# Inverse standard deviations of a fused transformer kernel's last stage: a seed on ACT and Newton steps on DVE in place of a power on POOL

## The chip, the cores and the metric

One core of one Trainium2 chip. The kernel is one launch, and its time is the device time of the program in microseconds (us). It is written in Bass: each engine (PE for matmuls, DVE for vector work, ACT for activations, POOL for general work and indirect DMA, SP for plain DMA) has its own instruction list, runs it in order, and meets the others at semaphores. A `wait_ge` holds everything that stands behind it on its engine; a `drain` lets an instruction read what the one before it on the same engine wrote.

## The reference

Two layers over x, 32 sequences of 64 tokens with 128 features, each sublayer on a normalised x and added to it:

```
x = x + L0_xattn(layernorm(x), ctx)     # correlation attention by FFT, top 4 delays
x = x + L0_ffn(layernorm(x))            # 8 experts, 2 per token, capacity 512
x = x + L1_xattn(layernorm(x), ctx)     # one-head attention, masked; its result is layer-normed
x = x + L1_ffn(layernorm(x))            # 8 of 32 adapters summed to one 128x128 matrix
layernorm(v) = (v - mean(v)) / sqrt(var(v) + 1e-5)
```

The last stage of the kernel, which the change touches, does three things: it adds to x the two expert rows of every token (the end of `L0_ffn`), and does the whole of `L1_xattn` and `L1_ffn`. Three inverse standard deviations (var + eps) ** -0.5 per token are needed there: of x before the attention, of the attention's result, and of x before the adapters.

## The kernel before

The 2048 tokens lie in 16 tiles of 128 tokens (one token per partition); a group is two tiles (`PER = 2`), so there are 8 groups. Four stages follow one another: the first attention; the routing tables; the experts, which write their rows to `ybuf` in device memory; and the last stage. Every engine runs the last stage as a software pipeline written out by hand: `sweep(step, lag)` calls `step(j, k)` for k = 0, 1, ..., and in step k an engine works on group k (`on(k, 0)`), group k-1 (`on(k, 1)`), k-2 and k-3, each with a later part of the work.

- POOL, before the steps, issues the gathers of the first `AHEAD = 5` tiles. A gather (L566) is an indirect DMA of 128 rows from `ybuf` into `y_all`; there are two per tile, 32 in all. Then in step k it waits for `s_var3`, raises `ve3` to the power -0.5 into `rstd3` (L576), and issues the gathers of two more tiles. So one list holds both the fetching and the powers. Step 5 issues the last tile's.
- DVE in step k: waits for the gathers of group k and adds them to x with the gate's weights (L1397, L1403, then `s_x2`); waits for `s_rstd3_ok`, the powers of step k-1; evicts the scores of group k-1 with their `rstd3` (L1414) and the attention's output of group k-3 (L1421); takes the row maxima (L1428), the batch statistics of group k (L1431) and of group k-3 (L1434), and their aggregates (L1443); writes the output of group k-4 (L1450); and last writes the variances plus eps of all three kinds into `ve3` (L1458 to L1462, then `s_var3`).
- ACT in step k: squares of the attention's output of group k-2 (L745), copies of x's transposes and of x itself (L753, L755), the copy for group k-3 (L761), the exponentials of group k-1 (L767), the copy L774, and last the copy of the transposed weights `pT_g` (L780).
- PE in step k: transposes and scores of group k, transposes of group k-3, then of the softmax weights of group k-1 (L1065), the adapters' product (L1072), and the weighted values (L1080).

Only in step 0 no powers are waited for. From step 3 to step 7 `ve3` holds all three kinds, 128x6; in steps 0 and 1 one kind, 128x2, and in step 2 two kinds.

Of the kernel before, what the change touches and what calls it, by code (L numbers as in the profile page):

```python
# [19 lines left out]
I32 = mybir.dt.int32  # L20
# [4 lines left out]
P = 128  # L25
# [3 lines left out]
PER = 2  # L29
# [17 lines left out]
AHEAD = 5  # L47
# [34 lines left out]
def constants():  # L82
# [6 lines left out]
    small[:, 32:48] = -0.5  # L89
    small[:, 48:64] = 1 + np.arange(P)[:, None] + P * np.arange(TILES)[None, :]  # L90
# [8 lines left out]
def build(nc, x, ctx, mask, Wq0, bq0, Wk0, bk0, Wv0, bv0, Wo0, bo0, wg, w1, b1, w2, b2,  # L99
          Wq1, bq1, Wk1, bk1, Wv1, bv1, Wo1, bo1, g0, beta0, WA, bA, ids, weights, consts, out):  # L100
    es = ExitStack()
    with es:
# [25 lines left out]
        neghalf = small[:, 32:48]  # L128
        row_id = small[:, 48:64]
# [140 lines left out]
        ve3 = sb("ve3", [P, 3, PER])  # L270
# [112 lines left out]
        s_rstd3_ok = sem("s_rstd3_ok")  # L383
        s_x2 = sem("s_x2")
# [21 lines left out]
        g_in = [sem(f"s_gather{i}") for i in range(AHEAD + 1)]  # L406
# [13 lines left out]
        def sweep(step, lag):  # L420
            for j in range(GROUPS + lag):
                step(j, j)

# [63 lines left out]
        def _(pool):  # L487
# [76 lines left out]
            def gather(t):  # L564
                for k in range(2):
# [3 lines left out]
                                            ).then_inc(g_in[t % len(g_in)], 16)  # L569

            def step(j, k):
                if k < GROUPS + 3:
                    pool.wait_ge(s_var3, j + 1)
                    rows = slice(0 if k < GROUPS else 1 if k < GROUPS + 2 else 2,
                                 3 if k > 2 else 2 if k == 2 else 1)
# [10 lines left out]
            for j in range(GROUPS + 3):  # L586
                step(j, j)
# [3 lines left out]
        def _(act):  # L591
# [149 lines left out]
            def step(j, k):  # L741
# [34 lines left out]
                if on(k, 1):  # L776
# [3 lines left out]
                    act.activation(pT_g[:], bank[1][:, 0:GC], ACT.Copy).then_inc(s_pT_ev, 1)  # L780

# [310 lines left out]
        def _(v):  # L1092
# [299 lines left out]
            def step(j, k):  # L1392
                if on(k, 0):
                    for t in range(PER):
                        i = PER * j + t
                        v.wait_ge(g_in[i % len(g_in)], 32 * (i // len(g_in) + 1))
# [10 lines left out]
                if k > 0:  # L1407
                    v.wait_ge(s_rstd3_ok, j)
# [82 lines left out]
```

## Time and profile before

| | us |
|---|---|
| median of 3 runs | 238.71 |
| the runs | 235.74, 238.71, 239.23 |
| profiled execution, its time | 236.37 |
| its span | 234.5 |
| busy: PE, DVE, ACT, POOL | 183.5, 140.2, 114.7, 126.0 |
| first gather of the last stage starts | 162.65 |

The span is the trace's own time from the first to the last event of the profiled execution; the execution's time is 1.87 us more. Times in the trace count from the span's start. The last stage is its last 72 us. A row of the timeline gives start, duration, engine, line, operation, output and inputs with their shapes, and in brackets the idle time of the engine before it and what ended it. Where a row stands for two like instructions (x2) its duration is that of the pair.

### The profile page before, as it was taken

The numbers are of one execution on the slowest core, as the hardware profiler recorded it, in microseconds if no ns is written. First come the engines' busy times: TensorE is split into PE (matmuls) and PEld (weight loads), VectorE is DVE, ScalarE is ACT, GpSimd is POOL, SyncE is SP. The second block draws the span as 40 slices with busy tenths as digits, with TensorE's granted clock in tenths as the row PEclk, the third lists the DMA queues.
The fourth block names the chain that finished last, engine by engine and source line by source line (L and its number), as shares of the span: only waits on it lengthen the run. The fifth ranks groups of instructions, "written<-read, shape, count | busy, mean of one in ns | idle before, by whom it ended". The sixth has DMA issues, their size and how long they took to land.

```text
span 234.5 us, 4025 instructions
## 1 busy us (share of the span) xinstructions
PE 183.5 (78%) x1114; PEld 143.0 (61%) x1114; DVE 140.2 (60%) x574; ACT 114.7 (49%) x313; POOL 126.0 (54%) x136
## 2 busy tenths in 40 slices
PE   7658899998787869599999999990058776778750
PEld 2547799997776659366787667870045454555430
DVE  4667698989967873737675425101245578776750
ACT  2457888775344676645334543370013554455520
POOL 4205018888584557745877770002778888863220
PEclk9988999999998599889999999998555899999997
DMA  6939991111101002212212321011221112211010
GB/s 222 275 82 311 309 355 59 48 34 48 46 24 48 1 6 52 58 34 78 68 34 78 92 81 37 16 45 45 56 55 46 46 45 59 60 51 38 22 48 22
DMA packets 19769, 18.35 MB, mean 78 GB/s; under 512 B 2545, under 2 KB 16167, under 8 KB 19623
## 3 DMA queue, kind: packets, MB, share of 16 engines
q1 hardware_dynamic: 17370, 13.40, 18.8%
q0 software_dynamic: 2368, 4.73, 7.7%
q8 instruction: 8, 0.13, 0.2%
q14 instruction: 11, 0.08, 0.1%
q10 hardware_dynamic: 12, 0.00, 0.0%
HBM read 13.93 MB, written 4.19 MB: 77 GB/s over the span
## 4 chain that ended last, share of the span: by engine, by line
PE 40%; DVE 17%; POOL 17%; issue 10%; ACT 4%; DVEq 4%; SPq 4%; DMA 2%; POOLq 0%; ACTq 0%
PE bank L993 13%; POOL y_all L566 12%; PE bank L1003 12%; POOL rstd L576 4%; DVE h_g L1284 2%; DVE picked L1180 2%; PE bank L984 2%; SPq L442 1%; DVE sv_g L1187 1%; DVE top L1170 1%; PE bank L833 1%; PE bank L949 1%; DMA w_c<-in_L_ffn_weights 1%; PE bank L952 1%; PE bank L950 1%
## 5 line engine op out<-in xcount | busy, mean ns | idle before, releaser
L555 POOL DMA_INDIRECT xr_g<-expert_rows_in,row_of x32 | 38.5, 1204 | 17.5 <-PE bank L984 7.7
L566 POOL DMA_INDIRECT y_all<-expert_rows_out,from_slot x32 | 30.7, 961 | 31.5 <-DMA expert_rows_out<-y_g 22.7
L726 ACT ACTIVATE h_g<-bank,cols 128x512 f32<-128x512 f32 x32 | 22.0, 687 | 33.0 <-PE bank L993 33.0
L993 PE MATMUL bank<-xrT_g,w_g 128*128 128x512 f32 x64 | 30.6, 623 | 1.6 <-issue 1.6
L1003 PE MATMUL bank<-w_all,h_g 128*128 (+1 forms) x256 | 29.9, 275 | 0.0
L1003 PEld LDWEIGHTS bank<-w_all,h_g 128*128 128x128 f32 x256 | 29.3, 192 | 0.5 <-issue 0.5
L993 PEld LDWEIGHTS bank<-xrT_g,w_g 128*128 128x128 f32 x64 | 12.1, 200 | 14.4 <-issue 14.4
L576 POOL TENSOR_TENSOR rstd<-ve,cst 128x6 f32<-128x6 f32 (+2 forms) x11 | 12.1, 1096 | 13.9 <-DVE ve L1462 13.8
L1029 PE MATMUL bank<-cst,x_all 128*128 128x128 f32 x16 | 4.2, 351 | 15.4 <-DVE x_all L1403 15.4
L1397 DVE SCALAR_TENSOR_TENSOR x_all<-y_all,gate,x_all 128x128 f32<-128x128 f32 x16 | 5.7, 357 | 15.8 <-DMA y_all<-expert_rows_out,from_slot 15.8
L525 POOL TENSOR_SCALAR xh_g<-x_all,mv,rstd 128x128 f32<-128x128 f32 x16 | 13.3, 832 | 2.2 <-DMA expert_rows_in<-xh_g 1.5
L1382 DVE TENSOR_TENSOR y_g<-bank,b_b 128x512 f32<-128x512 f32 x8 | 5.5, 691 | 14.0 <-PE bank L1003 14.0
L1311 DVE COPY w_g<-w_all 128x512 f32<-128x512 f32 x8 | 3.4, 426 | 17.3 <-PE bank L993 17.3
L519 POOL TENSOR_TENSOR rstd<-ve,cst 128x2 f32<-128x2 f32 x8 | 5.7, 718 | 14.7 <-DVE ve L1232 14.7
L1029 PEld LDWEIGHTS bank<-cst,x_all 128*128 128x128 f32 x16 | 2.0, 164 | 18.2 <-issue 11.6
L753 ACT ACTIVATE x2T_g<-bank 128x256 f32<-128x256 f32 x8 | 3.1, 383 | 17.5 <-PE bank L1029 17.2
L502 POOL TENSOR_TENSOR rstd<-ve,cst 128x4 f32<-128x4 f32 (+1 forms) x3 | 3.7, 1231 | 12.6 <-DVE ve L1113 12.6
L1080 PE MATMUL bank<-vw_all,pT_g 128*128 128x256 f32 x32 | 9.7, 429 | 1.0 <-ACT pT_g L780 0.9
L833 PE MATMUL bank<-cst,qk_g 128*128 128x128 f32 x32 | 7.0, 300 | 3.9 <-DVE qk_g L1205 3.9
L745 ACT ACTIVATE square_g<-bank 128x128 f32<-128x128 f32 x16 | 4.3, 273 | 11.3 <-PE bank L1080 11.3
L601 ACT ACTIVATE xh_g<-x_all,nmr,rstd 128x128 f32<-128x128 f32 x16 | 6.9, 482 | 4.5 <-DVE nmr L1118 4.5
L536 POOL DMA_INDIRECT a_rows<-in_L_ffn_W,a_idx x8 | 7.9, 990 | 2.2 <-issue 2.2
(248 smaller groups left out, 505.1 us busy)
## 6 DMA issues: line engine op xcount, KB each, us to landing
w_all<-in_L_ffn_w SPq DMA_DIRECT2D x1, 2048.0 KB, 9.8
expert_rows_out<-y_g SPq DMA_DIRECT2D x8, 256.0 KB, 2.3
mask_i<-in_mask_Bx1xS_ik SPq DMA_DIRECT2D x1, 1024.0 KB, 8.2
expert_rows_in<-xh_g SPq DMA_DIRECT2D x8, 128.0 KB
out<-fin_g SPq DMA_DIRECT2D x8, 128.0 KB, 1.8
ctx_all<-in_ctx SPq DMA_DIRECT2D x1, 768.0 KB, 7.7
cst<-in_constants SPq DMA_DIRECT2D x1, 640.0 KB, 4.0
x_all<-in_x SPq DMA_DIRECT2D x2, 256.0 KB, 3.6
```

The source lines that it names most:

```text
L525: last = pool.tensor_scalar(xh2_g[:, t, :], x1_all[:, i, :], mv2[:, i, 0:1], rstd2[:, i:i + 1], ALU.subtract, ALU.mult)
L536: pool.indirect_dma_start(out=a_rows[:, i, :], out_offset=None, in_=WA.rearrange("a o d -> (a o) d"), in_offset=bass.IndirectOffsetOnAxis( ...
L555: pool.indirect_dma_start(out=xr_g[:, e % 2, c, :], out_offset=None, in_=xbuf, in_offset=bass.IndirectOffsetOnAxis(ap=row_of[:, e * SC + c ...
L566: pool.indirect_dma_start(out=y_all[:, t, k, :], out_offset=None, in_=ybuf, in_offset=bass.IndirectOffsetOnAxis(ap=from_slot[:, k, t:t + 1 ...
L576: pool.tensor_tensor(rstd3[:, rows, :], ve3[:, rows, :], neghalf[:, 0:3 * PER].rearrange("p (n t) -> p n t", n=3)[:, rows, :], ALU.pow).th ...
L601: last = act.activation(xh_g[:, t, :], x_all[:, bass.ds(PER * j + t, 1), :].rearrange("p a d -> p (a d)"), ACT.Identity, bias=nmr1[:, bass ...
L726: act.activation(h_g[:, c, :], bank[1 + c][:, :], ACT.Gelu, bias=cols36[:, bass.ds(HC * e + c, 1)]).then_inc(s_gelu, 1)
L833: pe.matmul(bank[3][:, t * P:(t + 1) * P], qk_g[:, t, 0, :], c1, start=True, stop=False)
L993: pe.matmul(bank[1 + c][:, :], w1_g[:, c * P:(c + 1) * P], xrT_g[:], start=True, stop=True).then_inc(s_f1, 1)
L1003: last = pe.matmul(bank[6][:, s * D:(s + 1) * D], h_g[:, c, s * P:(s + 1) * P], w2_all[:, bass.ds(e, 1), c, :].rearrange("p a d -> p (a d) ...
L1029: last = pe.transpose(bank[0][:, t * P:(t + 1) * P], x1_all[:, PER * j + t, :], ident)
L1080: last = pe.matmul(bank[4 + 2 * (k - 1 & 1)][:, 2 * t * D:2 * (t + 1) * D], pT_g[:, t * P:(t + 1) * P], vw_all[:, PER * (j - 1) + t, :, :] ...
```

## The change

In steps 0 to 5 the powers are no longer POOL's. ACT, at the end of its step k, waits for `s_var3`, reads `ve3` as 32-bit integers and computes `near3 = exp(scale * bits + bias)`, a first value from the float's exponent and mantissa bits. DVE, in step k+1, betters it twice by r' = r * (1.5 - 0.5 * v * r * r): two `squared`, two `times_variance`, two `nearer`, six small instructions, spread between its additions of the gathered rows and the batch statistics of group k, which are moved ahead of the wait for the scores. POOL issues all 32 gathers one after another and takes up the powers from step 6 on (`POW_FROM = 6`). `ve3` gets two halves by step, and the gathers get a semaphore for each tile. `near3`, `square3`, `half3`, `nearer3` lie in the space of `st1`, which is free by then.

```
+POW_FROM = 6
+SEED_SCALE = -0.5 * float(np.log(2.0)) / 2 ** 23
+SEED_BIAS = 0.5 * float(np.log(2.0)) * 126.957
...
 # POOL
-            def step(j, k):
-                if k < GROUPS + 3:
-                    pool.wait_ge(s_var3, j + 1)
...
-                    pool.tensor_tensor(rstd3[:, rows, :], ve3[:, rows, :],
-                                       neghalf[:, 0:3 * PER].rearrange("p (n t) -> p n t", n=3)[:, rows, :],
-                                       ALU.pow).then_inc(s_rstd3_ok, 1)
-                for t in range(PER * k + AHEAD, min(PER * k + AHEAD + PER, TILES)):
-                    gather(t)
-            for t in range(AHEAD):
+            for t in range(TILES):
                 gather(t)
+            for k in range(POW_FROM, GROUPS + 3):
+                rows = live_rows(k)
+                pool.wait_ge(s_var3, k + 1)
+                pool.tensor_tensor(rstd3[:, rows, :], ve3[:, k % 2, rows, :],
...
+                                   ALU.pow).then_inc(s_rstd3_ok, 1)
 # ACT, at the end of its step
                     act.activation(pT_g[:], bank[1][:, 0:GC], ACT.Copy).then_inc(s_pT_ev, 1)
+                if k < POW_FROM:
+                    rows = live_rows(k)
+                    act.wait_ge(s_var3, j + 1)
+                    act.activation(near3[:, rows, :], ve3[:, k % 2, rows, :].bitcast(I32), ACT.Exp,
+                                   bias=seed_bias, scale=SEED_SCALE).then_inc(s_near3, 1)
 # DVE
             def step(j, k):
+                near_by = 0 < k <= POW_FROM
+                rows = live_rows(k - 1)
+                half = (near3[:, rows, :], nearer3[:, rows, :], rstd3[:, rows, :])
+                def squared(n):
+                    if near_by:
+                        v.tensor_tensor(square3[:, rows, :], half[n], half[n], ALU.mult)
+                def times_variance():
+                    if near_by:
+                        v.scalar_tensor_tensor(out=half3[:, rows, :], in0=square3[:, rows, :], scalar=-0.5,
+                                               in1=ve3[:, (k - 1) % 2, rows, :], op0=ALU.mult, op1=ALU.mult)
+                def nearer(n):
+                    if near_by:
+                        v.scalar_tensor_tensor(out=half[n + 1], in0=half3[:, rows, :], scalar=1.5, in1=half[n],
+                                               op0=ALU.add, op1=ALU.mult)
                 if on(k, 0):
                     for t in range(PER):
...
-                    v.drain()
+                if near_by:
+                    v.wait_ge(s_near3, j)
+                squared(0)
+                if k <= POW_FROM:
+                    v.drain()
+                if on(k, 0):
+                    if k > POW_FROM:
+                        v.drain()
                     for t in range(PER):
...
                     last.then_inc(s_x2, 1)
-                if k > 0:
-                    v.wait_ge(s_rstd3_ok, j)
+                times_variance()
+                if on(k, 0):
+                    v.drain()
+                    for t in range(PER):
+                        v.bn_stats(st3[:, 0, t, :], x1_all[:, PER * j + t, :])
+                nearer(0)
+                if on(k, 0):
+                    v.drain()
+                    for t in range(PER):
+                        v.bn_aggr(mv3[:, 0, t, :], st3[:, 0, t, :])
+                squared(1)
+                if near_by:
+                    v.drain()
+                times_variance()
+                if near_by:
+                    v.drain()
+                nearer(1)
+                if near_by:
+                    v.drain()
+                if k > POW_FROM:
+                    v.wait_ge(s_rstd3_ok, j - POW_FROM)
                 if on(k, 1):
                     v.wait_ge(s_scr, j)
...
-                if on(k, 0):
-                    for t in range(PER):
-                        v.bn_stats(st3[:, 0, t, :], x1_all[:, PER * j + t, :])
```

## Rows read from the trace of the kernel before

**Rows 1.** Chain that ended last from 140 us on, share by line.
```profile
by line: POOL y_all L566 30.3%; issue 14.4%; PE bank L1003 11.3%; POOL rstd L576 10.5%; PE bank L993 7.7%; DMA expert_rows_out<-y_g 2.4%; DVE x_all L1421 2.0%; DVE fin_g L1450 1.5%; DVE nmax L1428 1.3%; DVE st L1434 1.3%; DVE mv L1443 1.3%;
```

**Rows 2.** Timeline of POOL in the last stage: start, duration, [idle before it].
```profile
173.89 0.94 POOL L566 DMA_INDIRECT y_all<-expert_rows_out,from_slot  x1 [0.31 <-issue]
174.85 0.76 POOL L576 TENSOR_TENSOR rstd<-ve,cst 128x2 f32<-128x2 f32 x1
...
205.11 1.36 POOL L576 TENSOR_TENSOR rstd<-ve,cst 128x6 f32<-128x6 f32 x1
...
210.42 1.38 POOL L576 TENSOR_TENSOR rstd<-ve,cst 128x6 f32<-128x6 f32 x1 [1.48 <-DVE ve L1462]
```

**Rows 3.** The tile that the gathers fill, from 160 us: one line, and landing.
```profile
L566 POOL DMA_INDIRECT y_all<-expert_rows_out,from_slot x32: 940/952/1008, 162.7 to 208.0; - x32
...
DMA to landing us min/median/max: 2.4/2.5/3.5
```

**Rows 4.** Timeline of DVE, steps 1 to 8: the score lines and step 1.
```profile
173.99 0.35 DVE L1397 SCALAR_TENSOR_TENSOR x_all<-y_all,gate,x_all 128x128 f32<-128x128 f32 x1 [2.26 <-DMA y_all<-expert_rows_out,from_slot]
174.41 0.61 DVE L1403 SCALAR_TENSOR_TENSOR x_all<-y_all,gate,x_all 128x128 f32<-128x128 f32 x2
175.65 0.61 DVE L1414 SCALAR_TENSOR_TENSOR sc_g<-bank,rstd,penalty 128x128 f32<-128x128 f32 x2 [0.62 <-POOL rstd L576]
...
181.39 0.61 DVE L1414 SCALAR_TENSOR_TENSOR sc_g<-bank,rstd,penalty 128x128 f32<-128x128 f32 x2 [0.61 <-POOL rstd L576]
...
187.45 0.61 DVE L1414 SCALAR_TENSOR_TENSOR sc_g<-bank,rstd,penalty 128x128 f32<-128x128 f32 x2 [1.00 <-POOL rstd L576]
...
206.50 0.61 DVE L1414 SCALAR_TENSOR_TENSOR sc_g<-bank,rstd,penalty 128x128 f32<-128x128 f32 x2 [0.98 <-POOL rstd L576]
...
211.87 0.60 DVE L1414 SCALAR_TENSOR_TENSOR sc_g<-bank,rstd,penalty 128x128 f32<-128x128 f32 x2
...
217.12 0.61 DVE L1414 SCALAR_TENSOR_TENSOR sc_g<-bank,rstd,penalty 128x128 f32<-128x128 f32 x2 [1.44 <-POOL rstd L576]
```

**Rows 5.** Timeline of DVE, the rest of steps 6 and 7.
```profile
208.06 0.47 DVE L1431 BATCH_NORM_STATS2 st<-x_all 128x6 f32<-128x128 f32 x2
...
208.84 0.14 DVE L1437 SCALAR_TENSOR_TENSOR eps<-psums 128x2 f32<-128x2 f32 x1
209.05 0.38 DVE L1443 BATCH_NORM_AGGREGATE mv<-st 128x2 f32<-128x6 f32 x4
...
210.17 0.16 DVE L1462 TENSOR_SCALAR ve<-mv 128x2 f32<-128x2 f32 x1
...
211.34 0.61 DVE L1403 SCALAR_TENSOR_TENSOR x_all<-y_all,gate,x_all 128x128 f32<-128x128 f32 x2 [0.43 <-issue]
```

**Rows 6.** Timeline of DVE near 104 us: small operations that depend on one another.
```profile
104.58 0.17 DVE L1343 TENSOR_SCALAR both_g<-both_g 128x16 f32<-128x16 f32 x1
104.83 0.25 DVE L1345 RECIPROCAL both_g<-both_g 128x16 f32<-128x16 f32 x1
```

**Rows 7.** Timeline of PE and ACT, steps 1 to 3: the weights turned, and copied.
```profile
178.08 0.69 PE L1065 MATMUL bank<-cst,p_g 128*128 128x128 f32 x2 [0.38 <-ACT p_g L767]
...
178.80 0.38 ACT L780 ACTIVATE pT_g<-bank 128x256 f32<-128x256 f32 x1 [0.78 <-PE bank L1065]
...
184.52 0.38 ACT L780 ACTIVATE pT_g<-bank 128x256 f32<-128x256 f32 x1 [0.53 <-PE bank L1065]
...
190.34 0.44 PE L1065 MATMUL bank<-cst,p_g 128*128 128x128 f32 x2 [0.37 <-ACT p_g L767]
...
190.82 0.38 ACT L780 ACTIVATE pT_g<-bank 128x256 f32<-128x256 f32 x1 [0.26 <-PE bank L1065]
```

**Rows 8.** A small ACT operation, by its line: least, median, greatest ns.
```profile
L687 ACT ACTIVATE kb<-bank x1: 167/167/167, 77.0 to 77.0; 128x2 f32<-128x2 f32 x1
```

**Rows 9.** Windows of 6 us: busy us by engine, TensorE's granted clock, DMA.
```profile
176.00:182.00 6.00, 5.14 (x17) 3.57 (x16) 3.32 (x13) 2.37 (x12) 4.87 (x6) 0.50 0.17 45
...
188.00:194.00 6.00, 4.76 (x25) 3.29 (x25) 3.95 (x21) 3.17 (x13) 4.88 (x6) 1.00 0.17 44
```

More of the change, by code:

```diff
@@ L89, in constants @@
     small[:, 32:48] = -0.5
+    small[:, 17] = SEED_BIAS
     small[:, 48:64] = 1 + np.arange(P)[:, None] + P * np.arange(TILES)[None, :]
@@ L128, in build @@
         neghalf = small[:, 32:48]
+        seed_bias = small[:, 17:18]
         row_id = small[:, 48:64]
@@ L269, in build @@
         a_mean = sb("a_mean", [P, 1])
-        ve3 = sb("ve3", [P, 3, PER])
+        ve3 = sb("ve3", [P, 2, 3, PER])
+        near3, square3, half3, nearer3 = (st1[:, n, :].rearrange("p (n t) -> p n t", t=PER) for n in range(4))
         rstd3 = sb("rstd3", [P, 3, PER])
@@ L383, in build @@
         s_rstd3_ok = sem("s_rstd3_ok")
+        s_near3 = sem("s_near3")
         s_x2 = sem("s_x2")
@@ L405, in build @@
         s_xr_in = [sem(f"s_xr_in{i}") for i in range(2)]
-        g_in = [sem(f"s_gather{i}") for i in range(AHEAD + 1)]
+        g_in = [sem(f"s_gather{i}") for i in range(TILES)]
         def tiles(t, g):
@@ L422, in sweep, with live_rows @@
                 step(j, j)
+        def live_rows(k):
+            return slice(0 if k < GROUPS else 1 if k < GROUPS + 2 else 2, 3 if k > 2 else 2 if k == 2 else 1)
         def out_bank(k):
@@ L568, in gather @@
                                                 ap=from_slot[:, k, t:t + 1], axis=0)
[L569 to L587 removed]
+                                            ).then_inc(g_in[t], 16)
+            for t in range(TILES):
+                gather(t)
+            for k in range(POW_FROM, GROUPS + 3):
+                rows = live_rows(k)
+                pool.wait_ge(s_var3, k + 1)
+                pool.tensor_tensor(rstd3[:, rows, :], ve3[:, k % 2, rows, :],
+                                   neghalf[:, 0:3 * PER].rearrange("p (n t) -> p n t", n=3)[:, rows, :],
+                                   ALU.pow).then_inc(s_rstd3_ok, 1)
         @block.scalar
@@ L1439, in step @@
                 v.drain()
-                for n, lag in ((0, 0), (1, 3)):
+                if on(k, 3):
                     for t in range(PER):
-                        if on(k, lag):
-                            v.bn_aggr(mv3[:, n, t, :], st3[:, n, t, :])
+                        v.bn_aggr(mv3[:, 1, t, :], st3[:, 1, t, :])
                 if on(k, 4):
@@ L1457, in step @@
                         v.wait_ge(s_squared, j - 1)
-                        last = v.tensor_tensor(ve3[:, 1, :], squares[:, k % 2, :], eps3[:], ALU.add)
+                        last = v.tensor_tensor(ve3[:, k % 2, 1, :], squares[:, k % 2, :], eps3[:], ALU.add)
                     if on(k, 0):
-                        last = v.tensor_scalar(ve3[:, 0, :], mv3[:, 0, :, 1], EPS, None, ALU.add)
+                        last = v.tensor_scalar(ve3[:, k % 2, 0, :], mv3[:, 0, :, 1], EPS, None, ALU.add)
                     if on(k, 3):
-                        last = v.tensor_scalar(ve3[:, 2, :], mv3[:, 1, :, 1], EPS, None, ALU.add)
+                        last = v.tensor_scalar(ve3[:, k % 2, 2, :], mv3[:, 1, :, 1], EPS, None, ALU.add)
                     last.then_inc(s_var3, 1)
```

3 lines of the change are left out of this document (1 added, 2 removed).

## The prediction

> **What bounds the kernel now.** I read the chain that ended last first. From 140 us on, POOL's gathers hold 30.3% of it and POOL's powers 10.5% [rows 1]. In the timeline of POOL the reader is to see one list without a hole: a gather every 1.25 us (0.94 of work, 0.31 of issue), and between them the powers, 0.76 us for two columns and 1.36 for six [rows 2]. So from step 3 on POOL needs four gathers and a power, 4 x 1.25 + 1.36 = 6.36 us a step. In DVE's timeline I call the start of the score eviction (L1414) in step k S1 to S8. S1 to S6 stand at 175.65, 181.39, 187.45, (193.79, 200.14), 206.50, each with an idle time that POOL's power ended [rows 4]: 30.85 us for five steps, the last three 6.35 each. So POOL's list sets the pace up to step 6; S7 and S8 (211.87, 217.12) follow from DVE's own work and a bare wait for the power.
>
> **What the change takes away.** The six powers of steps 0 to 5 leave POOL's list. 32 gathers from 162.7 at 1.25 us put the last at 162.7 + 31 x 1.25 = 201.4 instead of 208.0; a gather lands 2.5 us after its start [rows 3]. Two groups' tiles cost 5.0 us a group: group 1 is whole at 173.9 as before, group 7 at 203.9 instead of 210.5. That alone would be worth 6.6 us. What is late next is the question, and it has to be answered step by step on DVE and ACT.
>
> **What DVE gets: the chain from the seed to the scores.** The six Newton instructions have at most 6 columns. The nearest rows: operations of 16 columns that depend on one another follow at 0.25 us (104.58 to 104.83) [rows 6], the scalar-tensor-tensor of two columns and what reads it at 0.21 (208.84 to 209.05) [rows 5]. From the moment DVE sees `near3` to the scores there stand, in order:
> - squared and drain: 0.24;
> - the pair L1403: 0.61 [rows 4]; times_variance begins beside its end and shows 0.06, drain 0.07: together 0.74;
> - the pair of batch statistics: 0.47 [rows 5], nearer behind it 0.06, drain 0.07: 0.60;
> - the aggregates: four take 0.38, one more costs 0.065, so a pair 0.25 [rows 5]; squared behind it 0.08, drain 0.08: 0.41;
> - times_variance 0.21, nearer 0.21.
>
> Sum 2.41 us. All of it is ahead of the scores, while before only L1397 and L1403 were. What comes back: behind the scores a pair of statistics (0.39: the two pairs begin at 208.06 and end about 208.84) and two of four aggregates (0.13) fall away, 0.52. Bounds: a link is at least 0.08 (nothing but issue) only where nothing reads it at once, which isn't so here, and at most the reciprocal's 0.25 + 0.08 = 0.33 [rows 6]; six at that price are 0.6 us a step more. I stay at 0.21 to 0.24, the rows of the same operations.
>
> **What ACT gets, and the new wait.** The seed stands behind the copy of `pT_g`, the last of ACT's step. Its cost isn't shown: a copy of two columns takes 0.167 [rows 8], a 128x256 copy 0.38 [rows 7]; I take 0.28, as it has a bias from memory and few columns. It overlaps the copy by 0.09 as ACT's neighbours do, and DVE sees it 0.05 after: pT's end + 0.24. The wait for `s_var3` on ACT costs nothing where the variances are written before pT's end: in step 6 they end 3.83 us after the scores begin (206.50 to 210.33) [rows 4, 5], 3.31 after the change; pT ends 3.75 after them (187.45 to 191.20) [rows 4, 7]. Behind ACT's wait stand the next step's squares and copies of x, which have about 1 us of slack. On DVE the wait for `near3` holds L1403 and all behind it.
>
> So there is a ring: scores, maxima, exponentials, PE's turning, pT's copy, seed, Newton steps, scores.
> - S1: L1397 of group 1 still starts at 173.99 and ends at 174.34; the seed of step 0 is long there; squared overlaps 0.08. S1 = 174.34 - 0.08 + 2.41 = 176.7, 1.0 later than before, as the power was quicker than the Newton steps.
> - S2: pT ended 3.53 after S1 (178.80 + 0.38 - 175.65) [rows 4, 7], of which 0.35 was ACT's copy of x in front of the exponentials; that copy hangs on L1403, which hardly moves, so it gets out of the way: 3.18. S2 = 176.7 + 3.18 + 0.24 + 2.41 = 182.5.
> - S3: 3.51 after S2 (184.90), less 0.45 for the same reason: 3.06. S3 = 182.5 + 3.06 + 0.24 + 2.41 = 188.2.
> - S4 to S6: 3.75 + 0.24 + 2.41 = 6.40 each. S6 = 207.4, before 206.50.
> - S7: the variances of step 6 end 3.31 after S6; L1397's pair (begins 0.09 earlier, 0.61, drain 0.08), L1403 0.61, statistics 0.55 and aggregates 0.32 with their drains, another 0.08: 5.5. The power of step 6 hides beside that. But before, L1403 stood 0.43 idle in this step while the power ran (210.42 to 211.80) [rows 2, 5]; I add it: S7 = 207.4 + 5.9 = 213.3.
> - S8: as before, 217.12 - 211.87 = 5.25, less the 0.52: 218.0. Behind S8 nothing changes.
>
> So S8 is 0.9 us later than before: span 235.4, execution 236.37 + 0.9 = 237.3. That execution was 2.3 under the median of the runs, 238.71; I forecast **239.6**. The gathers' 6.6 us are not gained, since DVE alone needs about 6.2 us a step: 3.31 - 0.09 + 0.61 - 0.08 + 2.41. The ring through ACT adds 0.2.
>
> **A rule against the trace.** L1403 takes 0.61 at 174.41, wholly beside a gather (173.89 to 174.83) [rows 2, 4], and 0.61 at 211.34, without one; its idle 0.43 lay beside a power [rows 2, 5]. The Trainium skill, "SBUF — State Buffer", Who interferes with whom, says that a DVE instruction with two SBUF inputs and a GpSimd instruction that reads SBUF exclude each other for a whole instruction. By that, L1403 of step 7 would wait until the power's end, 0.45 us more, and the sum would be 1.4 in place of 0.9; the trace shows a hold, but one that ended inside the power.
>
> **The rivals.**
> - *The gathers' pace.* If Newton's instructions hid beside the big ones and the seed came early, the steps would follow the fetch at 5.0 us: group 7 6.6 us earlier, 232.1. For it: POOL's share of the chain. Against it: DVE's 6.2 us. Chance 0.04.
> - *TensorE's clock stays low.* At 176 to 182 the granted clock is 0.50, the 1.2 GHz level, after PE stood idle in the wait for the gathers; from 188 on it is 1.00 [rows 9]. The turning in the ring takes 0.69 at the one and 0.44 at the other [rows 7]. The ring holds two such pairs, and the four passes of the scores in front of one, which I take as two pairs: 4 x 0.25 = 1.0 us a step. If the slower early steps kept the level low from S3 to S8, 5 us: 244.6. It decides once the clock isn't back by S4. Against it: PE has the same work in steps of nearly the same length. Chance 0.07.
> - *Gathers hold the Newton steps.* If the hold seen beside the power held the six two-input instructions beside gathers as well, each meets a gather by chance and waits 0.94 x 0.94 / (2 x 1.25) = 0.35 us: 2.1 a step, in the four to five steps until the fetch ends, 9 us: 249. Against it: 16 L1403 and 16 L1397 at 0.35 us [rows 4]. Chance 0.03.
> - *The fetch isn't continuous*, as POOL has to wait inside 32 gathers in a row. Group 7 has 7 us of slack at its use (about 211), so this is worth nothing up to there: 239.6 too. Chance 0.04.
>
> **How the numbers follow.** The forecast has 0.82. Its own bounds: seed at 0.17 and DVE's 6.2 us as the pace, no hold in step 7: -0.2 x 5 - 0.43, 238.2; all links at the reciprocal's price and the seed at 0.38: 0.7 x 6 = 4.2 more, 243.8. The runs of before differ by 3.5 us among themselves, so the range goes under the lower bound: 236.5 to 243.5. Outside are the fast rival, the two slow ones, and a little of the upper bound. About 2% (4.8 us) is what a measurement of this kernel can tell from no change. Faster: 0.04. Slower: the two slow rivals and 0.03 of the forecast's upper end, 0.13. Within 2%: 0.83.
>
> **What would show it.** Right: 32 gathers from 162.7 to 201.4 without a power; in steps 2 to 6 DVE's idle time at squared or L1403 ended by ACT's `near3`, not by a DMA; `near3` directly behind pT's copy at about 0.28 us; 2.4 us from the seed to L1414; S2 to S6 at 182.5, 188.2, 194.6, 201.0, 207.4; the clock 1.00 from 188 on. Wrong: L1397 still waiting for gathers in steps 4 to 6 (gathers' pace), PE's turning at 0.69 after 190 (clock), or Newton's instructions far over 0.25 apart. The sum hangs most on the 2.41: each 0.2 us in it is 1.2 us of the time.

## The result, and the profile after

The changed kernel takes 238.6 us (median of 4 runs, 238.06 to 239.58) beside 237.2 us for the kernel before in the same series (4 runs, 234.62 to 239.23). The executions of either kernel fall into a faster and a slower state, so each ratio here is taken from fast runs alone, and isn't the quotient of the two medians: it is 1.012, interval 1.007 to 1.017. Run again beside the experiments the changed kernel takes 238.1 beside 236.4, ratio 1.008, interval 1.005 to 1.012. So the change costs two to three us by the two series and 1.7 us by the two profiled spans (234.5 before, 236.2 after); that is less than 2%, but it is a loss, and not the gain that POOL's list seemed to promise.

The last stage starts at times between 161.1 and 164.9 us in the runs below, so the table counts everything from the start of the first gather (162.65 before, 162.48 after). "Last" is the start of the last output's line (L1450, after the change L1497), "tail" is Last less S8.

| run | S1 | S3 | S6 | S8 | Last | tail |
|---|---|---|---|---|---|---|
| before | 13.00 | 24.80 | 43.85 | 54.47 | 65.70 | 11.23 |
| predicted | 14.05 | 25.55 | 44.75 | 55.35 | 66.6 | 11.23 |
| after | 14.03 | 25.83 | 45.86 | 55.98 | 68.08 | 12.10 |
| after, again | 14.02 | 25.69 | 45.71 | 55.82 | 67.88 | 12.06 |

The rest of the span, from Last to its end, was 6.15 us before and is 5.64 after (5.63 again); with the first gather's 0.17, S8's 1.51 and the tail's 0.87 that makes the 1.7 us of the spans. From S8 to the end of the span it is 17.38 us before and 17.74 after, so of the tail's 0.87 only 0.36 reaches the end.

The line of Last, in the timeline of DVE, before and then after: it waited for POOL's power, and now it waits for PE.

```profile
228.35 0.61 DVE L1450 SCALAR_TENSOR_TENSOR fin_g<-bank,rstd,x3b_g 128x128 f32<-128x128 f32 x2 [1.01 <-POOL rstd L576]
```

```profile
230.56 0.61 DVE L1497 SCALAR_TENSOR_TENSOR fin_g<-bank,rstd,x3b_g 128x128 f32<-128x128 f32 x2 [1.52 <-PE bank L1079]
```

First the chain that ended last from 140 us on, by line. POOL's gathers had 30.3% of it and its powers 10.5% [rows 1]; now they have 6.8 and 3.5, and ACT and DVE stand in the list instead.

```profile
by line: PE bank L1010 11.1%; issue 10.3%; PE bank L1000 7.1%; POOL y_all L575 6.8%; ACT p_g L769 4.0%; POOL rstd L587 3.5%; DVE sc_g L1465 2.7%; PE bank L1072 2.6%; DMA y_all<-expert_rows_out,from_slot 2.6%; DMA expert_rows_out<-y_g 2.4%; 
```

The timeline of POOL after (start, duration, [idle before]) answers to [rows 2]: 32 gathers in a row, 1.25 us each, the last 6.7 us earlier than before [rows 3], and then ten us of nothing, until the power of step 6.

```profile
162.48 0.94 POOL L575 DMA_INDIRECT y_all<-expert_rows_out,from_slot  x1 [22.72 <-DMA expert_rows_out<-y_g]
...
201.24 0.95 POOL L575 DMA_INDIRECT y_all<-expert_rows_out,from_slot  x1 [0.30 <-issue]
211.76 1.39 POOL L587 TENSOR_TENSOR rstd<-ve,cst 128x6 f32<-128x6 f32 x1 [9.58 <-DVE ve L1509]
```

The timeline of ACT in step 3, the copy of [rows 7] and the seed right behind it:

```profile
191.67 0.38 ACT L782 ACTIVATE pT_g<-bank 128x256 f32<-128x256 f32 x1 [0.26 <-PE bank L1072]
191.95 0.29 ACT L786 ACTIVATE st<-ve,cst 128x6 f32<-128x6 int32 x1
```

The timeline of DVE after. The first block is step 4's chain from the seed to the scores, which answers to [rows 4]; then three places that the text comes back to.

```profile
192.28 0.17 DVE L1406 TENSOR_TENSOR st<-st 128x6 f32<-128x6 f32 x1 [0.66 <-ACT st L786]
192.52 0.61 DVE L1435 SCALAR_TENSOR_TENSOR x_all<-y_all,gate,x_all 128x128 f32<-128x128 f32 x2
193.05 0.16 DVE L1410 SCALAR_TENSOR_TENSOR st<-st,ve 128x6 f32<-128x6 f32 x1
193.28 0.49 DVE L1443 BATCH_NORM_STATS2 st<-x_all 128x6 f32<-128x128 f32 x2
193.68 0.15 DVE L1415 SCALAR_TENSOR_TENSOR st<-st 128x6 f32<-128x6 f32 x1
193.91 0.25 DVE L1448 BATCH_NORM_AGGREGATE mv<-st 128x2 f32<-128x6 f32 x2
194.07 0.13 DVE L1406 TENSOR_TENSOR st<-st 128x6 f32<-128x6 f32 x1
194.28 0.17 DVE L1410 SCALAR_TENSOR_TENSOR st<-st,ve 128x6 f32<-128x6 f32 x1
194.52 0.17 DVE L1415 SCALAR_TENSOR_TENSOR rstd<-st 128x6 f32<-128x6 f32 x1
194.84 0.61 DVE L1465 SCALAR_TENSOR_TENSOR sc_g<-bank,rstd,penalty 128x128 f32<-128x128 f32 x2 [0.15 <-issue]
...
201.16 0.17 DVE L1410 SCALAR_TENSOR_TENSOR st<-st,ve 128x6 f32<-128x6 f32 x1 [0.43 <-issue]
...
211.59 0.61 DVE L1422 SCALAR_TENSOR_TENSOR x_all<-y_all,gate,x_all 128x128 f32<-128x128 f32 x2
212.27 0.61 DVE L1435 SCALAR_TENSOR_TENSOR x_all<-y_all,gate,x_all 128x128 f32<-128x128 f32 x2
...
225.38 0.16 DVE L1505 TENSOR_TENSOR ve<-squares,eps 128x2 f32<-128x2 f32 x1 [0.45 <-issue]
```

What to see: in step 4 the gathered rows have long been added, and the wait that ended last is for ACT's seed (0.66 us), then six small lines stand between the additions, the statistics and the scores, 2.56 us in all. Ahead of the lines at 201.16 and 225.38 DVE stood still for 0.43 and 0.45 us with no releaser; such an idle time is called a stop below. At 211.59 to 212.88 the additions run at their full pace beside a power (211.76 to 213.15).

Last, the tail. The window from 224 to 230 (its columns are those of [rows 9]) and the timeline of PE in the last two groups:

```profile
224.00:230.00 6.00, 4.09 (x17) 3.13 (x16) 3.14 (x17) 1.44 (x5) 1.71 (x2) 0.80 0.14 40
```

```profile
224.22 0.59 PE L1065 MATMUL bank<-b_sel,w_rep 128*128 128x256 f32 x2
225.08 0.68 PE L1079 MATMUL bank<-a_mat,x3T_g 128*128 128x128 f32 x4 [0.27 <-DVE fin_g L1497]
227.41 0.55 PE L1058 MATMUL bank<-cst,x_all 128*128 128x128 f32 x2 [1.65 <-DVE x_all L1472]
227.75 1.06 PE L1064 MATMUL bank<-x_all,cst 128*128 128x256 f32 x2
228.60 1.06 PE L1065 MATMUL bank<-b_sel,w_rep 128*128 128x256 f32 x2
```

The granted clock was 1.00 in this window before the change, and is 0.80 now: PE stood idle 1.65 us behind the late variances, and in the group after that L1065 takes 1.06 us for what took 0.59 one group earlier, the lower of the clock's two levels.

### The profile page after: what moved, and what is told of

Its sections match the earlier page's. It is cut to its first block, busy times and chain, and to the rows that moved or that the text cites. A ratio compares the mean times of both kernels' runs of the same rounds, so it can differ in the third digit from the quotient of the medians.

```text
span 236.2 us, 4094 instructions
## 1 busy us (share of the span) xinstructions
PE 184.5 (78%) x1114; PEld 143.9 (61%) x1114; DVE 145.2 (61%) x610; ACT 115.5 (49%) x319; POOL 119.0 (50%) x130
## 4 chain that ended last, share of the span: by engine, by line
PE 45%; DVE 19%; ACT 8%; issue 8%; DVEq 6%; POOL 4%; SPq 4%; DMA 3%; ACTq 0%; POOLq 0%
PE bank L1000 12%; PE bank L1010 12%; POOL y_all L575 3%; ACT p_g L769 2%; DVE h_g L1291 2%; PE bank L991 2%; POOL rstd L587 1%; SPq L451 1%; DVE picked L1187 1%; PE bank L956 1%; DMA w_c<-in_L_ffn_weights 1%; PE bank L875 1%; PE bank L959 1%; DVE sc_g L1465 1%; PE bank L957 1%
## 5 line engine op out<-in xcount | busy, mean ns | idle before, releaser
L575 POOL DMA_INDIRECT y_all<-expert_rows_out,from_slot x32 | 30.3, 945 | 32.2 <-DMA expert_rows_out<-y_g 22.7
L587 POOL TENSOR_TENSOR rstd<-ve,cst 128x6 f32<-128x6 f32 (+2 forms) x5 | 5.4, 1086 | 22.2 <-DVE ve L1509 22.2
L1422 DVE SCALAR_TENSOR_TENSOR x_all<-y_all,gate,x_all 128x128 f32<-128x128 f32 x16 | 5.2, 350 | 12.4 <-DMA y_all<-expert_rows_out,from_slot 12.4
L1050 PE MATMUL bank<-kT_all,x2T_g 128*128 128x128 f32 x32 | 6.4, 329 | 7.1 <-DVE sc_g L1465 7.1
L1050 PEld LDWEIGHTS bank<-kT_all,x2T_g 128*128 128x128 f32 x32 | 5.0, 225 | 10.4 <-issue 8.8
L763 ACT ACTIVATE x3T_g<-bank 128x256 f32<-128x256 f32 x8 | 3.1, 384 | 12.6 <-PE bank L1058 12.6
```

The costliest lines, as they stand in the source:

```text
L575: pool.indirect_dma_start(out=y_all[:, t, k, :], out_offset=None, in_=ybuf, in_offset=bass.IndirectOffsetOnAxis(ap=from_slot[:, k, t:t + 1 ...
L587: pool.tensor_tensor(rstd3[:, rows, :], ve3[:, k % 2, rows, :], neghalf[:, 0:3 * PER].rearrange("p (n t) -> p n t", n=3)[:, rows, :], ALU. ...
L1050: last = pe.matmul(bank[7][:, t * P:(t + 1) * P], x2T_g[:, t * P:(t + 1) * P], kT_all[:, PER * j + t, :], start=True, stop=True)
```

## The experiments

Theory at the start: the fetch no longer paces the stage; the ring through ACT and six Newton links on DVE do. Rivals: the moved statistics cost the time, or the powers' loss on POOL gains nothing because POOL never paced. The first four runs are compared with the kernel before at 236.41 us, the next four at 236.76, the last three at 237.22.

| run | ratio to before (interval) | S1 | S3 | S6 | S8 | Last | tail |
|---|---|---|---|---|---|---|---|
| the change again | 1.008 (1.005 to 1.012) | 14.02 | 25.69 | 45.71 | 55.82 | 67.88 | 12.06 |
| power from step 5 | 0.998 (0.994 to 1.002) | 14.10 | 25.78 | 44.52 | 54.62 | 66.20 | 11.58 |
| seed ahead of the copy | 0.997 (0.993 to 1.000) | 14.01 | 24.56 | 43.39 | 53.50 | 65.09 | 11.59 |
| one Newton step | 0.990 (0.986 to 0.995) | 13.42 | 24.61 | 42.70 | 52.81 | 64.04 | 11.23 |
| statistics alone | 0.999 (0.994 to 1.004) | 13.17 | 24.84 | 43.99 | 54.58 | 65.82 | 11.24 |
| seed only | 0.972 (0.966 to 0.978) | 13.26 | 23.55 | 39.69 | 49.80 | 61.03 | 11.23 |
| third order | 0.980 (0.972 to 0.988) | 13.46 | 23.94 | 41.22 | 51.33 | 62.55 | 11.22 |
| 32 drains | 1.002 (0.997 to 1.006) | 14.04 | 25.78 | 45.45 | 55.56 | 66.79 | 11.23 |
| 36 drains | 1.013 (1.004 to 1.023) | 14.02 | 25.70 | 46.53 | 57.00 | 68.23 | 11.23 |
| 28 drains | 1.003 (0.998 to 1.008) | 14.01 | 25.99 | 45.69 | 55.80 | 67.03 | 11.23 |
| before, 23 drains | 0.998 (0.993 to 1.003) | 12.98 | 24.75 | 43.85 | 54.43 | 65.68 | 11.25 |

**The change again**, with no edit, as the base for the others.

> The changed kernel itself, beside the others. Theory: steps 2 to 6 are paced by a ring (scores on DVE, exponentials on ACT, turning on PE, copy and seed on ACT, Newton steps on DVE), S8 at 218.5 and about 1.2% over the kernel before. Rival (the fetch still paces): DVE would wait for gathers in steps 4 to 6; it doesn't in the first trace. Second rival (the loss sits behind S8: an idle 0.45 us on DVE and a TensorE clock that falls in the last group): then those two come and go between executions, S8 stays and the ratio moves by up to 0.9 us.

It repeats within 0.2 us at every step, and so do its 0.43 us stop (at 201.13), the second one and the low clock at the end. So the second rival, in which these come and go between executions, isn't borne out by the two traces.

**Power from step 5.**

```
-POW_FROM = 6
+POW_FROM = 5
```

> POW_FROM = 5: the power of step 5 goes back to POOL, which has been idle since 202. Theory (Newton's links on DVE and the ring): S6 no longer waits for seed and links, S5 to S6 falls from 6.6 to 5.5 us, S8 and the end 1.1 us earlier than in the changed kernel. Rival (the fetch, or the part behind S8): no change, within 0.3 us.

S8 comes 1.2 us earlier than in the run without the edit. POOL has nothing to do by then, and DVE does without six links in step 6: S5 to S6 is 5.33 us, by this run's timeline of DVE, and from the second additions to the scores it is 1.43 us (205.59 to 207.02), where step 4 of the changed kernel has 2.32 (192.52 to 194.84).

```profile
201.69 0.61 DVE L1465 SCALAR_TENSOR_TENSOR sc_g<-bank,rstd,penalty 128x128 f32<-128x128 f32 x2 [0.15 <-issue]
...
205.59 0.61 DVE L1435 SCALAR_TENSOR_TENSOR x_all<-y_all,gate,x_all 128x128 f32<-128x128 f32 x2
...
207.02 0.60 DVE L1465 SCALAR_TENSOR_TENSOR sc_g<-bank,rstd,penalty 128x128 f32<-128x128 f32 x2
```

**Seed ahead of the copy.** ACT's seed block moves in front of the copy of `pT_g`, out of the ring.

```
+                if k < POW_FROM:
+                    rows = live_rows(k)
+                    act.wait_ge(s_var3, j + 1)
...
                 if on(k, 1):
                     act.wait_ge(s_pT, j)
...
                     act.activation(pT_g[:], bank[1][:, 0:GC], ACT.Copy).then_inc(s_pT_ev, 1)
-                if k < POW_FROM:
-                    rows = live_rows(k)
-                    act.wait_ge(s_var3, j + 1)
...
```

> ACT's seed ahead of the copy of the turned weights instead of behind it. Theory (the seed's place in the ring costs): squared starts 0.55 us earlier in step 2, up to 1.2 in all by step 3 (then the gathers of group 3 hold), 0.6 in step 4, 0.1 and 0.2 after; S8 about 2.0 us earlier. Rival (DVE's own work is the whole of it, the ring through ACT costs nothing): the same time, within 0.3 us. Rival (fetch): no change.

S8 comes 2.3 us earlier. The timeline of DVE shows the pace without the ring: from step 4 on `squared` (L1406) waits for nothing, and S3 to S4 is 5.89 us where it was 6.53. S4 to S5 (6.65, with a stop in it, ahead of 197.61) and S5 to S6 (6.29) show DVE's own work.

```profile
185.62 0.61 DVE L1465 SCALAR_TENSOR_TENSOR sc_g<-bank,rstd,penalty 128x128 f32<-128x128 f32 x2 [0.15 <-issue]
...
188.95 0.17 DVE L1406 TENSOR_TENSOR st<-st 128x6 f32<-128x6 f32 x1
...
191.51 0.61 DVE L1465 SCALAR_TENSOR_TENSOR sc_g<-bank,rstd,penalty 128x128 f32<-128x128 f32 x2 [0.15 <-issue]
...
198.16 0.61 DVE L1465 SCALAR_TENSOR_TENSOR sc_g<-bank,rstd,penalty 128x128 f32<-128x128 f32 x2 [0.15 <-issue]
```

**One Newton step.** The second `squared`, `times_variance` and `nearer` go, with their drains; the first `nearer` writes `rstd3`.

```
-half = (near3[:, rows, :], nearer3[:, rows, :], rstd3[:, rows, :])
+half = (near3[:, rows, :], rstd3[:, rows, :])
...
-                squared(1)
...
-                nearer(1)
```

> The second Newton step is left out, so the deviations have a relative error of up to 3.4e-4. Theory: each of S1 to S6 comes 0.6 us earlier against the one before (aggregates to scores falls from 0.93 to 0.33 us), S8 about 3.3 us earlier. Rival (the links hide, and the loss is the ring through ACT's place or the fetch): under 1 us.

S8 comes 3.0 us earlier: in step 4 it is 2.04 us from `squared` (193.44) to the scores (195.48) in place of 2.56, by this run's timeline of DVE. The last two of the links that are taken out stood bare, with nothing beside them on DVE. Some 0.36 of the 3.0 us is the stop of step 5, which this shorter list doesn't have.

```profile
193.44 0.17 DVE L1406 TENSOR_TENSOR st<-st 128x6 f32<-128x6 f32 x1 [0.66 <-ACT st L786]
...
195.48 0.61 DVE L1458 SCALAR_TENSOR_TENSOR sc_g<-bank,rstd,penalty 128x128 f32<-128x128 f32 x2 [0.15 <-issue]
```

**Statistics alone.** The kernel before, with `bn_stats` and `bn_aggr` of group k moved ahead of the wait for the powers, and no seed.

```
                     last.then_inc(s_x2, 1)
+                    v.drain()
+                    for t in range(PER):
+                        v.bn_stats(st3[:, 0, t, :], x1_all[:, PER * j + t, :])
+                    v.drain()
+                    for t in range(PER):
+                        v.bn_aggr(mv3[:, 0, t, :], st3[:, 0, t, :])
                 if k > 0:
                     v.wait_ge(s_rstd3_ok, j)
...
-                if on(k, 0):
-                    for t in range(PER):
-                        v.bn_stats(st3[:, 0, t, :], x1_all[:, PER * j + t, :])
...
```

> The kernel before with one part of the change alone: the statistics of group k stand ahead of the wait for the powers, and the powers stay on POOL. Theory (before the change POOL's list paced steps 1 to 6): S1 to S6 as in the kernel before, within 0.1 us, since DVE only fills the 1.0 us that it waited for the power; S7 up to 0.7 later, S8 0.5 back; the time within 0.5 us of before. Rival (DVE's own work paced before as well): the maxima come as before but the variances 0.5 us earlier a step, 2 to 3 us in all.

No change, 0.11 us at S8: while POOL's list paces, DVE does this work in its waits. What the move costs where DVE paces, this run can't show; the next one, which keeps it, does. In this timeline of DVE the 0.43 us stop sits in step 2 and not in step 7, though the powers stand where they stood.

```profile
181.65 0.35 DVE L1397 SCALAR_TENSOR_TENSOR x_all<-y_all,gate,x_all 128x128 f32<-128x128 f32 x1 [2.20 <-DMA y_all<-expert_rows_out,from_slot]
182.43 0.61 DVE L1403 SCALAR_TENSOR_TENSOR x_all<-y_all,gate,x_all 128x128 f32<-128x128 f32 x2 [0.43 <-issue]
```

**Seed only.** ACT writes the seed straight into `rstd3`; `squared`, `times_variance` and `nearer` are gone, and the wait for `s_near3` stands ahead of the scores.

```
-                    act.activation(near3[:, rows, :], ve3[:, k % 2, rows, :].bitcast(I32), ACT.Exp,
+                    act.activation(rstd3[:, rows, :], ve3[:, k % 2, rows, :].bitcast(I32), ACT.Exp,
...
```

> Newton's six instructions are left out and the seed itself is used, so the deviations of steps 0 to 5 are off by up to 1.5%. This is the price of the links on DVE, waits included. Theory: DVE's step is 5.4 to 5.5 us from step 3 on, S8 some 6 us earlier than in the changed kernel, and the time 1.5 to 2% under before; DVE waits for gathers in steps 1 to 3 only. Rival (the fetch binds anyway once the powers are gone): S3 to S8 follow the gathers at 5.0 us with DVE waiting for them in every step. Rival (the links hide): under 2 us of gain.

S8 comes 6.0 us earlier than in the changed kernel run again, which is the price of the links, and 4.7 earlier than before, which is what taking the powers off POOL gains without them. So POOL did pace, the gain is there, and the Newton links eat it and 1.3 us more: the second rival falls. The first falls with it, as the statistics stand ahead of the scores here too. From step 4 on DVE waits for no gather, and its own work takes 5.55 us a step, where the fetch would allow 5.0.

**Third order.** Seed ahead of the copy, `POW_FROM = 5`, and in place of two Newton steps one step of third order, r' = r * (1.875 + h * (0.375 * h - 1.25)) with h = v * r * r. ACT gives r and, by a second exponential, r * r. The four small instructions that are left on DVE (`off_one`, `slope`, `bend`, `nearest`) stand one behind each pair: the first additions, the second ones, the statistics, the aggregates.

```
+                    act.activation(square3[:, rows, :], ve3[:, k % 2, rows, :].bitcast(I32), ACT.Exp,
+                                   bias=seed_bias2, scale=2 * SEED_SCALE)
...
+                def off_one():
+                    if near_by:
+                        v.tensor_tensor(half3[:, rows, :], square3[:, rows, :], ve3[:, (k - 1) % 2, rows, :], ALU.mult)
+                def slope():
+                    if near_by:
+                        v.tensor_scalar(nearer3[:, rows, :], half3[:, rows, :], 0.375, -1.25, ALU.mult, ALU.add)
+                def bend():
+                    if near_by:
+                        v.tensor_tensor(nearer3[:, rows, :], nearer3[:, rows, :], half3[:, rows, :], ALU.mult)
+                def nearest():
+                    if near_by:
+                        v.scalar_tensor_tensor(out=rstd3[:, rows, :], in0=nearer3[:, rows, :], scalar=1.875,
+                                               in1=near3[:, rows, :], op0=ALU.add, op1=ALU.mult)
```

> A version meant to beat both: ACT gives the seed and its square, ahead of the copy of the turned weights; DVE betters it once with a step of third order (four instructions, each beside one of the four pairs, none alone in the chain); POW_FROM = 5. Theory: links cost 0.08 us each instead of 0.2, steps of 5.3 to 5.9 us, S8 about 213.5, 3.5 us before the kernel before and 4.9 before the changed one; ratio to before about 0.985. Rival (the number of links counts, not their place): four of six links leave 1.6 us of 2.4 a step, ratio about 0.99. Rival (fetch): DVE waits for gathers in every step.

2.0% under the kernel before (interval 1.2 to 2.8%), and the best of the versions that better the seed. Its timeline of DVE in step 5:

```profile
196.58 0.17 DVE L1409 TENSOR_TENSOR st<-st,ve 128x6 f32<-128x6 f32 x1
196.81 0.64 DVE L1441 SCALAR_TENSOR_TENSOR x_all<-y_all,gate,x_all 128x128 f32<-128x128 f32 x2
197.38 0.16 DVE L1413 TENSOR_SCALAR st<-st 128x6 f32<-128x6 f32 x1
197.61 0.49 DVE L1449 BATCH_NORM_STATS2 st<-x_all 128x6 f32<-128x128 f32 x2
198.01 0.15 DVE L1417 TENSOR_TENSOR st<-st 128x6 f32<-128x6 f32 x1
198.24 0.25 DVE L1454 BATCH_NORM_AGGREGATE mv<-st 128x2 f32<-128x6 f32 x2
198.40 0.13 DVE L1421 SCALAR_TENSOR_TENSOR rstd<-st 128x6 f32<-128x6 f32 x1
198.68 0.61 DVE L1465 SCALAR_TENSOR_TENSOR sc_g<-bank,rstd,penalty 128x128 f32<-128x128 f32 x2
```

From the first small line to the scores it is 2.10 us, against 2.56, and no wait for ACT stands ahead of it (0.34 and 0.21 us in steps 3 and 4). S8 comes 4.5 us earlier than in the changed kernel run again, but the run puts three edits together: alone, the early seed gave 2.3 of them and the power from step 5 1.2, so about 1.0 us is left for four links in place of six, if the parts add up. The run doesn't bear out its theory that a link behind a large pair costs 0.08 us: from the second additions to the scores it is 1.87 us (196.81 to 198.68) with three links behind such pairs and 1.43 with none, 0.15 each with their drains, against 0.18 each for the changed kernel's five (2.32). So its rival, that the number of links counts, is nearer than the theory on their price, while the sum of the time came out as the theory had it.

**Empty drains.** Four runs on the stops of 0.43 us. The edit is a loop on DVE ahead of the last stage, with 32, 36 or 28 drains in the changed kernel and 23 in the kernel before. A place is the number of an instruction in DVE's list as the kernel builds it, counted from 0, drains and waits included; the two stops of the changed kernel stand ahead of 672 and 800, that of the kernel before ahead of 672.

```
+            for _ in range(32):
+                v.drain()
+
             sweep(step, 4)
```

> The changed kernel with 32 more drains on DVE in front of the last stage, where DVE waits 7 us for the first gather. Two idle times of 0.43 us on DVE that nothing ends stand at the 672nd and the 800th instruction of DVE's list, in the kernel before (672nd alone; its list ends at 755) and in the changed one. Theory (they belong to a place in the list, 128 apart): they move to what was the 640th, the second eviction L1472 in step 4, and the 768th, the score line of step 8, where the wait of 1.4 us for the power hides it; the end 0.4 us earlier. Rival (they belong to an event of that moment, as a power or a gather): they stay in step 5 at L1410 and step 9 at L1505.

> The changed kernel with 36 empty drains on DVE ahead of its last stage, four more than in the run with 32. Theory: at the 544th, 672nd and 800th instruction of DVE's list the fetching of DVE's instructions holds it for 0.43 us, and a packet of the instruction queue follows some 0.65 us behind the end of the hold; it shows as idle time where that instruction is a drain with a small instruction ahead of it, and is hidden beside a pair of evictions or in a wait. With 36 drains the 672nd is the drain ahead of the scores of step 4 and the 800th the drain ahead of the variances of step 7. So two idle times of 0.43 us come: S8 0.86 us later than with 32 drains, 56.4 us behind the first gather, the tail behind it still 11.23 us. Rival: the idle times have nothing to do with the list's places, the 32 drains took them away in some other way, and four more change nothing: S8 at 55.56, no idle time over 0.2 us without a releaser. Time by the theory 0.4% above the run with 32 drains, by the rival the same.

> The changed kernel with 28 empty drains on DVE ahead of its last stage. By the theory of the list's places the 544th is then a drain in step 0, where DVE waits for gathers anyway, the 672nd the first of a pair of batch statistics behind the maxima in step 4, and the 800th an eviction in step 8, the second of its pair: at most 0.2 us shows at the 672nd, nothing at the others. S8 55.5 to 55.8 us behind the first gather, tail 11.23, packets of the instruction queue near these places. By the rival 28 drains are the same as 32, S8 55.56, or, if it is the number of drains that matters, between the changed kernel's 55.98 and 55.56.

> The kernel before with 23 empty drains on DVE ahead of its last stage. By the theory of the list's places the 0.43 us of idle time ahead of the second additions of step 7 go, as the 672nd instruction is then an eviction in step 6, and the 544th lies in a wait for gathers: S7 from 49.22 to 48.8 us behind the first gather, S8 from 54.47 to 54.04, no other idle time without a releaser. By the prediction's reading, in which POOL's power holds those additions, the idle time stays, as the power is still beside them: S7 49.2. Time the same within 0.3% either way.

With 32 drains the stops at L1410 and L1505 are gone, and Last comes 1.3 us earlier than in the changed kernel (0.42 at S8, 0.87 in the tail, which is 11.23 again); from the first gather to the end of the span it is 0.8 us less, 72.94 for 73.72. No stop showed where the theory of that run wanted one, at the evictions of step 4. The run alone left it half settled, and the trace of the instruction queue settled more: the list of transfers in a window of 0.1 us shows one packet of it at 201.8 in the changed kernel, 0.64 us behind the end of the stop. In the run with 32 drains there is such a packet at 197.7, 0.6 us behind the start of those evictions (L1472, 197.09): the fetch was there, beside a pair that takes 0.60. The packet's row in the changed kernel (queue, packets, MB, share of the window):

```profile
q14 instruction: 1, 0.01, 33.4%
```

With 36 drains both stops come back at the two places that were named, with packets at 196.2 and 218.8. Timeline of DVE of that run:

```profile
195.50 0.61 DVE L1465 SCALAR_TENSOR_TENSOR sc_g<-bank,rstd,penalty 128x128 f32<-128x128 f32 x2 [0.51 <-issue]
...
218.17 0.16 DVE L1505 TENSOR_TENSOR ve<-squares,eps 128x2 f32<-128x2 f32 x1 [0.44 <-issue]
```

S8 is 57.00 and not the 56.4 of the theory, and the time is at 1.013 where 1.006 was expected, with a wide interval. The stop of step 7 cost 0.35 us (S7 to S8 5.11, 4.76 with 32 drains), that of step 4 and what followed 1.18 (S3 to S5 14.23 and 13.05). The second part of that came from PE, by its timeline and the window of 194 to 200: it stood idle 1.78 us behind the stop (1.42 with 32 drains), the granted clock of that window is 0.72 (1.00 in the six us from 195 with 32 drains), and L1065 takes 1.06 us once more.

```profile
196.26 0.81 PE L1050 MATMUL bank<-kT_all,x2T_g 128*128 128x128 f32 x4 [1.78 <-DVE sc_g L1465]
...
198.14 1.06 PE L1065 MATMUL bank<-b_sel,w_rep 128*128 128x256 f32 x2
```

```profile
194.00:200.00 6.00, 4.22 (x18) 3.35 (x17) 4.34 (x24) 2.73 (x12) 4.48 (x6) 0.72 0.27 74
```

With 28 drains a stop sits in step 0, where the next work is a wait for gathers (timeline of DVE), and none later; S8 is 55.80, the upper end of what was expected, and no earlier than in the changed kernel run again (55.82). S3 is 0.30 us late there (25.99 for 25.69), ahead of the places in steps 4 and 8. PE's granted clock was 0.51 from 182 to 188, where the changed kernel had 0.90; that this made S3 late is likely, as the ring runs through PE, but not shown. From S3 to S8 it is 29.81 us, 29.78 with 32 drains and 30.13 in the changed kernel run again.

```profile
169.76 0.25 DVE L1448 BATCH_NORM_AGGREGATE mv<-st 128x2 f32<-128x6 f32 x2 [0.43 <-issue]
```

With 23 drains in the kernel before, the stop ahead of L1403 in step 7 [rows 5] is gone while the power still runs beside it (210.41 to 211.79), so the power was not its cause. But S7 is 49.18, not 48.8: DVE now waits 0.30 us for that same power, as its timeline shows, so in the kernel before the stop cost 0.04 us and no more. The packet lies at 206.2, inside the wait of step 6, a few instructions ahead of the place that was expected.

```profile
210.91 0.61 DVE L1403 SCALAR_TENSOR_TENSOR x_all<-y_all,gate,x_all 128x128 f32<-128x128 f32 x2
211.83 0.61 DVE L1414 SCALAR_TENSOR_TENSOR sc_g<-bank,rstd,penalty 128x128 f32<-128x128 f32 x2 [0.30 <-POOL rstd L576]
```

## Why the prediction came out as it did

**What was right, and what was luck.** The time, 238.6 us, lies inside the range of 236.5 to 243.5, 1.0 below the forecast of 239.6, yet the loss was larger than forecast: 1.7 us by the spans for 0.9. The forecast stood on a median of 238.71 for the kernel before, which was 237.2 in the series and 236.4 beside the experiments; from the profiled execution it came to 237.3, and that of the changed kernel took 238.06. So part of the number's closeness is luck, two errors of opposite sign. Step by step there was more to it.

The fetch: last gather at 201.24 for 201.4. S1: 14.03 us behind the first gather for 14.05. The seed: 0.29 us for 0.28, seen by DVE 0.23 us behind the end of the copy (192.05 to 192.28) for 0.24. The ring: in steps 2, 3, 4 and 6 DVE's wait at `squared` was ended by ACT, never by a gather from step 3 on. S8 behind S7: 4.76 for 4.7. The clock: 1.00 from 188 to 224.

And the core of it, that the gathers' 6.6 us would come to nothing, since DVE and its ring take their place: the run with the seed only has a gain of 4.7 us at S8 without the links, and a price of 6.0 for the links, and the one with one Newton step and the one with the early seed show who takes it. "DVE alone needs about 6.2 us a step" is borne out by the early seed, where S5 to S6 is 6.29 and S4 to S5 6.65, 6.29 without the 0.36 that a stop adds. The ring adds 0.24 to that, for the 0.2 of the prediction: S3 to S4 is 6.53 in the changed kernel.

**The 2.41 was too small.** Link by link in step 4: squared 0.24 for 0.24, the additions 0.76 for 0.74, the statistics 0.63 for 0.60, aggregates and squared 0.37 for 0.41, times_variance 0.24 and nearer 0.32 for 0.21 each. The last holds most of it: the scores start 0.15 us behind the end of `nearer`, where a drain and the wait for the scores' matmuls lie between. Sum 2.56. From S3 to S6 it is 20.03 us for 19.2. Of the 0.83 the links hold 0.45, three times 0.15, and the stop of step 5, the next point, 0.36: the chain of that step takes 2.92 us, in steps 4 and 6 it takes 2.56. The idle 0.43 holds some 0.07 that stands at such a place without a stop too.

**The hold of step 7 was read wrongly.** The 0.43 us of [rows 5] were put down to the power beside them, and carried over into S7. After the change the same additions run at 0.61 beside the power, S7 is 5.36 us behind S6 for 5.9, and the stop stands in step 5, where no power runs, and once more in step 9. The Trainium skill, "SBUF — State Buffer", Who interferes with whom, would have DVE's additions and POOL's power exclude each other; these runs disagree twice (211.59 to 212.88 in the changed kernel, 210.91 in the one before with drains). With 23 drains the kernel before shows what the stop had cost it in that step: 0.04 us. So 0.43 us of the sum were in the wrong step, and it was luck that a stop of nearly that size stood in step 5; the second stop was missing.

**"Behind S8 nothing changes" failed.** The tail grew by 0.87 us, behind a stop at L1505. The runs with 28 and 32 drains have no stop there and a tail of 11.23, so the stop and what followed it are the whole of it. With the early seed the same stop stands at the same line, PE stands idle as long (1.64 us), but the clock holds (1.00 from 220 to 226): tail 11.59, so the stop alone is 0.36, and the other 0.51 came with the lower clock. PE's line of the early seed, beside the one at 227.41 above:

```profile
223.51 0.44 PE L1058 MATMUL bank<-cst,x_all 128*128 128x128 f32 x2 [1.64 <-DVE x_all L1472]
```

The 0.51 didn't reach the end: from S8 to the end of the span it is 17.74 us in both. Why the clock fell in the one and not in the other, and why the stretch behind Last is 0.51 us shorter where it had fallen, stays open.

Put together: 0.9 us were predicted at S8 and 1.5 came, and of the tail's 0.9, not foreseen at all, 0.36 reached the end. From the first gather to the end of the span that is 1.87 us (71.85 before, 73.72 after). Some 0.8 of them have nothing to do with the arithmetic of the seed: they hang on the places of DVE's instructions in its list, as the 32 drains show, with which the changed kernel is at 1.002 and 1.09 us of the loss are left.

## What to carry to other kernels

Taking work off the engine that paces pays only so far as the engines that get it have room for it: of the 4.7 us that POOL's list had to give, six links on DVE and a seed at the end of ACT's ring gave all back and 1.3 more, while four links, with the seed out of the ring and one power back on POOL, kept 2.0% of the whole time. Put the producer of a seed ahead of the copy that closes the ring, and give work back to an engine as soon as its list has run dry (`POW_FROM = 5`). Before an idle time without a releaser is put down to a neighbour, look whether it follows the place in the instruction list: an edit that only lengthens the list moves it.

## What the runs showed of the hardware

- In the last stage DVE stops for 0.43 to 0.51 us ahead of instruction 544, 672 or 800 of its list, 128 apart, and a packet of the instruction queue follows 0.6 to 0.7 us behind the end of each stop: 211.34 and 212.0 before; 201.16 and 201.8, 225.38 and 226.0 after; 182.43 and 183.1 with the statistics alone; 169.76 and 170.4 with 28 drains; 195.50 and 196.2, 218.17 and 218.8 with 36; and in three runs that were not made for it, 226.66 and 227.3 with the power from step 5, 178.29 and 179.0 with the seed only, 178.13 and 178.8 with the third order. In all of these the instruction ahead of the place is a drain (with 36 drains a wait stands between them once). Where the place lies in a wait for another engine, or right behind a large instruction with no drain between, the packet comes and no such idle time shows (197.7 with 32 drains, 206.2 with 23); behind a small instruction with no drain it was 0.22 us (179.94, with one Newton step). The Trainium skill, "Runtime: NRT & Kernel Launch", Instruction fetch mechanics, speaks of blocks of 256 instructions whose crossing is mostly hidden; here it is 128 on DVE, and it is not hidden where the place stands behind a drain. That the fetch causes the stop is inferred from the places and the packets; the runs don't show how.
- A stop of 0.43 us on DVE's path cost 0.35 to 0.36 where the clock held (step 5 of the changed kernel, step 7 with 36 drains, the tail of the early seed), and 1.2 where PE's longer idle time was followed by the lower clock (36 drains, step 4).
- Two columns or six make no difference to the small instructions on DVE in the changed kernel: 0.13 to 0.21 us, and 0.20 to 0.26 from one to the next instruction behind its drain.
